# The last expert's second product: four fp32 products per token block, or three passes over rounded halves

### Which function is being tuned?

```python
x = x + xattn(layernorm(x), ctx, ctx)            # 2 x 256 tokens, 128 features
n = layer_norm(res, g2, be2)                     # inside the expert layer
probs = softmax(flat @ router_w)                 # 8 experts, the top 2 weighted, the rest 0
h = silu(einsum('td,edf->tef', flat, w1) + b1)   # 512 hidden features per expert
y = einsum('tef,efd->ted', h, w2) + b2
out = einsum('te,ted->td', combine, y)
return res + out
```

### What does the change do?

The last expert's second weights are split into high and low parts too (one more rounded copy on VectorE, one more subtraction on GpSimd), and so are its four hidden chunks (three more rounded copies on ScalarE, four more subtractions on VectorE). Silu of these chunks writes to its PSUM bank instead of SBUF. Each of the 16 fp32 products of the last expert becomes three fp32r products of the same shape: 128x128 stationary, 128 moving. The weighing of experts 4 and 5 moves to after the low parts of chunks 27 and 29. `result` shares the memory of `zb`, a tile of an earlier stage.

```diff
-            return chunk_ps(n)[:] if n < LAST else hid[:, n % FC]
+            return chunk_ps(n)[:]
...
-                    if e + ACT_HIGH < E - 1:
-                        second_low(e + ACT_HIGH)
+                    second_low(e + ACT_HIGH)
...
-                if n <= LAST:
-                    high_part(n - 1)
+                high_part(n - 1)
+            high_part(NCH - 1)
...
-            weighing = {e * FC + WEIGH_LAG: e for e in range(E - 1)}
-            for n in range(LISTED_LOWS, LAST):
+            weighing = {min(e * FC + WEIGH_LAG, NCH - 7 + 2 * (e - 3)): e for e in range(E - 2)}
+            for n in range(LISTED_LOWS, NCH):
...
-                    if (n - HIGH_AT) // FC + ACT_HIGH < E - 1:
-                        second_high((n - HIGH_AT) // FC + ACT_HIGH)
+                    second_high((n - HIGH_AT) // FC + ACT_HIGH)
...
-            for e in range(E - 1):
-                if e * FC + WEIGH_LAG >= LAST:
-                    weigh(e)
+            weigh(E - 2)
...
-                pe.wait_ge(hid_ready, chunks[-1] + 1)
                 if chunks[0] == LAST:
-                    pe.wait_ge(w2_in[E - 1], 16)
+                    pe.wait_ge(w2l_ready, E)
                     pe.wait_ge(y_part_ready, E - 2)
-                    pe.wait_ge(weightT_ready, 1)
+                pe.wait_ge(hidl_ready, chunks[-1] + 1)
                 for i in range(T):
+                    part = slice(i * P, (i + 1) * P)
                     for n in chunks:
-                        last = nc.tensor.matmul(last_y_ps[i][:, 0:D], hid[:, n % FC, i * P:(i + 1) * P],
-                                                w2s[:, E - 1, n - LAST], start=(n == LAST), stop=(n == NCH - 1))
+                        c, buf = n % FC, n % H_BUFS
+                        last = three_passes(last_y_ps[i][:, 0:D], hidh[:, buf, part], hidl[:, buf, part], w2h[:, E - 1, c],
+                                            w2l[:, E - 1, c], n == LAST, n == NCH - 1)
                     if chunks[-1] == NCH - 1:
                         last.then_inc(last_y_ready, 1)
```

More of the change, by code:

```diff
@@ L108, in xattn_moe_kernel @@
         w1l = sb("w1l", [P, E, F], F32R)
-        w2h = sb("w2h", [P, E - 1, FC, D], F32R)
-        w2l = sb("w2l", [P, E - 1, FC, D], F32R)
+        w2h = sb("w2h", [P, E, FC, D], F32R)
+        w2l = sb("w2l", [P, E, FC, D], F32R)
         stats = sb("stats", [P, 2 * T + 1, 6])
@@ L164, in xattn_moe_kernel @@
         weight_all = sb("weight_all", [P, E - 1, N])
-        hid, y_part, acc = probs, pT[:, 0:2], pT[:, 2]
+        y_part, acc = pT[:, 0:2], pT[:, 2]
         hidh = sb("hidh", [P, H_BUFS, N], F32R)
         hidl = sb("hidl", [P, H_BUFS, N], F32R)
-        result = sb("result", [P, T, D])
+        result = zb
         warm = sb("warm", [P, 1])
```

### What does the profiler show before the change?

How to read it: one execution, slowest core, us unless ns; L and a number is a source line. 1 busy time by engine, 2 the same in 40 slices (tenths; PEclk the granted TensorE clock), 3 DMA queues, 4 the chain that set the end, 5 groups by cost and what they waited for, 6 DMA issues and landing times.

```text
span 73.1 us, 1241 instructions
## 1 busy us (share of the span) xinstructions
PE 67.5 (92%) x354; PEld 52.6 (72%) x355; DVE 53.7 (73%) x172; ACT 51.5 (71%) x107; POOL 38.9 (53%) x47
## 2 busy tenths in 40 slices
PE   5999999998786899999999999999999999999950
PEld 2256457997454898778788888878887778889940
DVE  1378889899999629999775768999994496606560
ACT  3446599898583589999998599998788878330000
POOL 5433624882949775089995790009959024770000
PEclk9999999999999999999999999999999999999999
DMA  0876699999940000000006998100000000000022
GB/s 2 247 191 172 140 332 320 312 338 338 334 138 5 0 0 0 0 0 0 0 18 159 306 188 306 45 4 0 0 0 0 0 0 0 0 9 0 0 74 70
DMA packets 9266, 7.40 MB, mean 101 GB/s; under 512 B 728, under 2 KB 7340, under 8 KB 9260
## 3 DMA queue, kind: packets, MB, share of 16 engines
q1 hardware_dynamic: 8444, 6.93, 32.5%
q10 hardware_dynamic: 816, 0.39, 1.8%
HBM read 7.04 MB, written 0.28 MB: 100 GB/s over the span
## 4 chain that ended last, share of the span: by engine, by line
PE 73%; DVE 11%; SPq 5%; POOL 3%; issue 3%; DMA 3%; DVEq 0%
PE bank L1094 18%; PE bank L1091 18%; PE bank L1090 18%; PE bank L1024 5%; PE bank L1133 5%; PE bank L1000 4%; POOL rstd L348 3%; DMA const_rows<-in_L_ffn_be_dram 3%; DVE qn L758 2%; DVE x L715 1%; PE bank L1077 1%; PE bank L1083 1%; PE bank L1045 1%; SPq L287 1%; PE bank L1078 1%
## 5 line engine op out<-in xcount | busy, mean ns | idle before, releaser
L839 DVE TENSOR_TENSOR hidl<-bank,hidh 128x512 fp32r<-128x512 f32 x28 | 19.0, 686 | 5.6 <-ACT hidh L525 5.4
L518 ACT ACTIVATE bank<-bank,const_cols 128x512 f32<-128x512 f32 x28 | 19.3, 699 | 3.1 <-PE bank L1094 2.5
L525 ACT CAST hidh<-bank 128x512 fp32r<-128x512 f32 x27 | 16.8, 634 | 0.0
L367 POOL TENSOR_TENSOR w1l<-w1s,w1h 128x512 fp32r<-128x512 f32 x8 | 10.4, 1306 | 6.8 <-DVE w1h L614 4.6
L426 POOL TENSOR_TENSOR pT<-pT 128x512 f32<-128x512 f32 x5 | 6.5, 1302 | 11.0 <-DVE pT L850 10.8
L1091 PE MATMUL bank<-hidh,w2l 128*128 128x512 f32 x28 | 11.2, 399 | 0.0
L1090 PE MATMUL bank<-hidh,w2h 128*128 128x512 f32 x28 | 11.2, 399 | 0.0
L1094 PE MATMUL bank<-hidl,w2h 128*128 128x512 f32 x28 | 11.2, 399 | 0.0
L1094 PE MATMUL bank<-n2l,w1h 128*128 128x512 f32 x27 | 10.7, 397 | 0.0
L1091 PE MATMUL bank<-n2h,w1l 128*128 128x512 f32 x27 | 10.7, 396 | 0.0
L1090 PE MATMUL bank<-n2h,w1h 128*128 128x512 f32 x27 | 10.7, 395 | 0.0
(11 more groups left out here) (136 smaller groups left out, 125.2 us busy)
## 6 DMA issues: line engine op xcount, KB each, us to landing
w1s<-in_L_ffn_w_dram SPq DMA_DIRECT2D x8, 256.0 KB, 5.2
w2s<-in_L_ffn_w_dram SPq DMA_DIRECT2D x8, 256.0 KB, 5.5
weight_all<-weight_rows SPq DMA_DIRECT2D x7, 256.0 KB, 5.5
kv<-in_ctx_dram ACTq DMA_DIRECT2D x1, 256.0 KB, 3.0
xs<-in_x_dram SPq DMA_DIRECT2D x2, 128.0 KB, 3.2
kv<-in_ctx_dram SPq DMA_DIRECT2D x1, 256.0 KB, 3.8
out_dram<-result SPq DMA_DIRECT2D x2, 64.0 KB, 1.5
out_dram<-result ACTq DMA_DIRECT2D x2, 64.0 KB, 1.6
```

The costliest lines, as they stand in the source:

```text
L367: nc.gpsimd.tensor_tensor(w1l[:, e], w1s[:, e], w1h[:, e].bitcast(F32), ALU.subtract).then_inc(w1l_ready, 1)
L518: nc.scalar.activation(activated(n), chunk_ps(n)[:], ACT.Silu, bias=const_cols[:, n:n + 1]).then_inc(hid_ready, 1)
L525: nc.scalar.copy(hidh[:, n % H_BUFS], activated(n)).then_inc(hidh_ready, 1)
L839: nc.vector.tensor_tensor(hidl[:, n % H_BUFS], activated(n), hidh[:, n % H_BUFS].bitcast(F32), ALU.subtract).then_inc(hidl_ready, 1)
```

### What were the times without the change?

| | |
|---|---|
| median of three runs | 74.97 us (74.91 to 76.77) |
| the profiled execution's time | 74.96 us |
| its span | 73.1 us |
| TensorE busy (products) | 67.5 us, 92% |
| VectorE busy | 53.7 us, 73% |
| ScalarE busy | 51.5 us, 71% |
| GpSimd busy | 38.9 us, 53% |
| granted TensorE clock | 9 (90% or more of full speed) in all 40 slices |

### What did the forecast say?

TensorE was taken to bound the end, so the last expert's products go straight to the time: 5.4 us against 3.58, 1.8 us more, with splits off the path and last store unchanged, giving 76.7 us, range 74.9 to 77.4 us.

### Faster or slower?

Change in run time: +1.6%.

The changed kernel takes 76.31 us (median of four runs, 76.08 to 78.07), the kernel before 74.94 us (four runs as well): 1.37 us more. The ratio is 1.0157 with a 95% interval of 1.0117 to 1.0196, so it is slower, by a little less than 2%. The medians and extremes include every run, the ratio leaves disturbed runs out.

What follows compares the result with a forecast made beforehand.

Steps and rivals of the forecast that it cites:

- the load sets the pace, not the columns: Last expert's products on TensorE: with 128 columns moving, weight loads set the spacing, 113 ns for fp32r as for fp32.
- the products' term: Last expert's products on TensorE: 48 x 0.113 = 5.4 us against 3.58, or 1.8 us more.
- the added splits stay off the path: Last addition of the weighted experts perhaps 0.5 us later than 67.88 us; TensorE reaches the transposes only at about 69.0 us.
- The end behind TensorE: End of the kernel: the last store is as before; no size given.
- The way to not slower: Last expert's fp32r loads overlap better, 48 x 0.058 = 2.8 us; transposes wait for the later sum; time near 74.7 us.
- fp32r lose its single pass: Opposite miss at the last expert's few columns: 48 x 0.225 = 10.8 us, near 82 us; chance one in eight.

### Why was the prediction right in its mechanism and its direction, and somewhat too high?

**Main cause.** The kernel got slower, 76.31 against 74.94 us, because each of the 48 fp32r products of the last expert has a weight load of its own and the products came no faster than their loads: 48 loads at about 0.11 us instead of 32. TensorE's products there took 5.27 us in place of 3.58. With all the added splits kept but 16 fp32 products (32 records) put back, the kernel took 0.9986 of the time before (interval 0.9948 to 1.0023); with two fp32r passes instead of three, 0.9975 (0.9937 to 1.0013).

**That the load sets the pace, not the columns: right.** The prediction read this from small products elsewhere in the kernel. The router's loads, 113 ns apart with 8 columns moving, show it for fp32; the fp32r loads with 256 columns moving, 115 ns apart, do not tell load from columns, as 512 columns take 0.23 us in the chain. That fp32r loads come as fast as fp32 ones was thus assumed, from their like durations, and it held: with 64 columns moving instead of 128 the spacing stayed at 0.11 us, and with 64 tokens stationary instead of 128 it fell to 0.06 us.

The Trainium skill, in "TensorE: Matmul & The Clock Gate", section "LDWEIGHTS (loading the stationary operand)", puts a load's time as the number of stationary columns over 1.2, in ns; as estimates from the Trainium skill this makes 107 ns for 128 columns and 53 ns for 64. The spacings measured here at the full clock, about 112 and 60 ns, agree in size and in going with the columns held; the records of the single loads are longer, 192 and 136 ns, and overlap.

The Trainium skill, in section "Back-to-back issue gap" of "TensorE: Matmul & The Clock Gate", gives about 81 ns per product with 128 columns moving; by it the 48 products would be 3.9 us, an estimate. Here they took 5.27 us, and the measurement decides.

**The size of the products' term: nearly right.** Forecast were 5.4 us for 48 products, 1.8 more than before; the chain shows 5.27, or 1.69 more. The transposes took 0.06 us less besides.

**That the added splits stay off the path: right, with little to spare.** Forecast was a sum of the other experts about 0.5 us later; it came 0.31 us later, at 68.19 us, and TensorE reached the transposes at 68.73, so the slack is only about half a microsecond. With fp32 products put back, or two passes in place of three, the transposes did wait for it, and VectorE's last operation started 0.43 and 0.52 us later than in the kernel before. ScalarE made four more rounded copies (31 against 27 of that shape), not the three that the description of the change names; TensorE did not wait for them.

**The end behind TensorE, taken to be as before: the step that missed.** The prediction says only that the last store is as before; the closing barrier behind it does not stand in its sum, and so is put at no change. The store was: SyncE was past its wait for the stores about 2 us after the start of VectorE's last operation, in the kernel before (72.4 against 70.42 us) and in the changed one (74.0 against 72.06). But the engines' wait for each other in the closing barrier fell from 0.5 to 0.2 us, all of it between GpSimd's two steps of the barrier (0.4 us apart before, 0.1 us after). From the start of VectorE's last operation to the end of the span it was therefore 2.68 us before (73.1 - 70.42) and 2.34 us after (74.4 - 72.06), and 1.64 us on the chain became 1.3 us of span and 1.37 us of time, where 1.8 was forecast. The kernel so stayed under the 2% mark (1.57%, interval 1.17 to 1.96), where slower by over 2% had been given the largest chance, 0.65.

Four more kernels keep the added splits (fp32 products put back, two passes, 64 columns moving, 64 tokens stationary), and all show the 0.2 us too, the first of them with TensorE's products as before, so the passes are not what shortened it. What did is open: the renamed result tile and the changed instruction streams of the other engines, GpSimd's among them, were not tried one by one.

**The way to not slower, fp32r loads that overlap better, did not occur, nor did fp32r lose its single pass:** the spacing was neither about 58 nor 225 ns.

### What carries over to other kernels?

Count weight loads, not passes over columns, where few columns move: three fp32r passes with 128 tokens stationary and 128 columns moving cost three loads of about 0.11 us, one fp32 product of that shape two. With 512 columns moving the columns count: there the chain shows 0.23 us for an fp32r pass, 0.70 us for three. The kernel's fp32 products with 512 columns moving, the attention scores, leave two records each, and four records take 1.75 us in the chain of the kernel before (start and length in us), which is 0.88 us per product:

```profile
8.70 1.75 PE bank L1024 x4
```

So three passes take less of TensorE's time there. The spacing of loads elsewhere in the trace, ahead of products with hardly any columns, gives the price of a load beforehand.

### What had not been expected

With only 64 columns moving, TensorE was busy throughout (2.60 of 2.60 us between 66.4 and 69.0, 0.60 of 0.60 between 70.0 and 70.6), and still its granted clock fell to half at about 70.7 us; before that it had run such products, with four transposes between them. The loads went from 0.11 to 0.21 us apart, so they follow the clock. It is one execution; in the profiled executions with 128 columns moving the clock stayed at 1.00 to the end. That the few columns brought the fall about is not shown: another execution of the changed kernel, with 128 columns moving, had a mean granted clock of 0.974.

The closing barrier differed by 0.3 us (0.5 against 0.2 us) between kernels with the same work on TensorE at the end, which is a fifth of the whole effect measured here. One more thing goes with it: the last transfer of instructions in the trace lies between 68 and 70 us in the changed kernel and the four variants, and only after 73.4 us, behind the last instruction, in the kernel before. Whether the two belong together is not shown.
